# mLSTM cross-attention and a ternary FFN: heads laid out by head pair and evacuated bank by bank, one mean per weight, and the first half handed to the FFN two tiles at a time

## The chip, the cores and the metric

The kernel runs on one core of a Trainium2 chip. The metric is the time of one execution in device microseconds (us); smaller is better. The core has five engines that run their own instruction streams side by side and meet through semaphores: TensorE (PE, matrix products), VectorE (DVE), ScalarE (ACT), GpSimd (POOL) and SyncE (SP, which here only issues transfers).

## What is computed

The reference takes 16 sequences of 64 tokens with 256 features, `x`, and as many context tokens, `ctx`. Cut to what matters:

```python
q = layernorm(x); k = v = ctx                       # 16 heads of 16
ig, fg = gates(q, k, v)                             # per head and token
D = exp(log_D - max_log_D)                          # decay, lower triangle
C = (q k^T / 4) * D
h = C v / (max(|sum C|, exp(-max_log_D)) + 1e-6)
x = x + headnorm(h) * ln_scale                      # mean and variance per head
xn = layernorm(x)
def bitlinear(a, w):                                # activations to 8 bit, weights to -1, 0, 1
    a = rmsnorm(a); s = 127 / max|a|; r = 1 / mean|w|
    return (clip(round(a * s)) / s) @ (clip(round(w * r), -1, 1) / r)
out = x + bitlinear(silu(bitlinear(xn, w1)) * bitlinear(xn, w2), w3)
```

The three weights of the FFN have 1024 x 256 elements each; each is scaled by the mean of its absolute values, rounded and clipped inside the kernel.

## The kernel before

The 1024 tokens are eight tiles of 128 (two sequences each). They go through the attention in two halves of four tiles (`HALF`), and a chunk is one half with one pair of heads: `CHUNKS` is 16, chunks 0 to 7 the first half and 8 to 15 the second.

**The loop.** `for k in range(CHUNKS // 2)` is written once on each of PE, ACT and DVE and takes two chunks per turn. PE lays the log decay in PSUM (L993, L1004), ACT takes its exponential into `D` (L528, `decay`), DVE multiplies the scores by it into `C` (L816, `gated_scores`), PE multiplies `C` by the centred values `vbd` into banks 4 to 6 (L1040, `weighted_values`) and computes the next scores (L983). Each engine runs its own text in order, so everything else that is written into a turn stands between two steps of this pipeline. The place of a head pair in banks 4 to 6 is `at = tl * PAIRS + hp`: tile first, pair second, so all three banks are full only when all eight chunks of a half are through.

**The heads.** After chunk 7, ACT copies the three banks to `hs` (L503, `evacuate_heads`), squares them (L510); DVE works out the normaliser (L722 to L728), the variance (L734, L735) and its inverse root (L741 to L744, with ACT's L514 and L516 between); POOL multiplies `hs` by the scale of the layer norm into `hw` (L361, `scale_heads`); DVE multiplies that by the inverse deviation into `hn` (L751, `head_norm`); POOL adds the input into `x1` (L368, `residual`). The second half does the same after chunk 15.

**The weights.** ACT sums |w1| and |w2| (L494), DVE |w3| (L791, in turn 3); in turn 4 one product of PE (L1026) and L796 and L799 on DVE give all three means. POOL then takes their reciprocals (L335) and for each weight multiplies and rounds it into a scratch tile that lies over `vs` (L343, four pieces), subtracts the rounding constant into bf16 (L347, four pieces); DVE clips (L804). The order on POOL is written by hand: w1, `scale_heads(0)`, `residual(0)`, w2, w3, `centre_x(0)`, `quantise_x(0)`, `scale_heads(1)`, `residual(1)`.

**The FFN's input.** DVE takes layer statistics of a half's four tiles (L759 to L766, `statistics`), ACT (first half) or POOL (second, L378) subtracts the mean into `q`, POOL takes an inverse root (L380), DVE finds the largest magnitude (L773) and the scales (L775 to L783, `factors_x`; L778 ends the ones that the quantising needs), POOL and ACT quantise (L386, L572), PE transposes the four tiles (L1057, after ten products that keep it warm, L927), and ACT or DVE copies them out (L576, L808).

**The FFN.** Per tile PE computes both up projections (L1141, eight products), ACT the Silu (L588), DVE the product (L886) and its largest magnitude (L899), POOL the inverse root mean square (L402 to L405) and the quantising (L412), PE transposes and multiplies by w3 (L1113, L1126). `statistics(1)` and `factors_x(1)` of the second half stand in DVE's text after tiles 0 and 1.

**Transfers.** SP issues, in this order: x, ctx, the first half of v, two small ones, w1, w2, then (after a wait on POOL) `gd<-gparts` and four `gl<-gd` of the first half's gates, the second half of v, w3, the same five of the second half, and the outputs.

Of the kernel before, what the change touches and what calls it, by code (L numbers as in the profile page):

```python
# [30 lines left out]
P = 128  # L31
# [31 lines left out]
MEANS_AT = 4  # L63
# [25 lines left out]
def build(nc, x, ctxT, vpair, wgate, bgate, lnw, w1T, w2T, w3T, cf, cb, ch, cd, out):  # L89
# [3 lines left out]
    with ctx:  # L93
# [3 lines left out]
        def sem(name):  # L97
# [78 lines left out]
        wtmp = vs[:, :, :].rearrange("p n d -> p (n d)")  # L176
        minus_one = sb("minus_one", [P, 3])
# [13 lines left out]
            parts_ready nfm_ready nfmT_ready floor_ready floor_bound res_ready n2_ready wabs3_ready vzero_ready vmean_ready vbd0_ready vbd1_ready sel_ready  # L191
            mrows_laid mrows_ready L_ready D_ready qk_ready C_ready cv_done h_evac sq_ready lw_ready w_ready sw_ready
            hw_ready hn_ready lv_ready
            x1_ready z_ready centred0 centred1 ra_ready qx_ready xq_ready xT_ready xq0_act xT_laid xqT0_ready xqT1_ready c_ready
            wabs_ready wsum_laid wall_ready wmean_ready wscale_ready wq_laid wq_ready
# [7 lines left out]
        def pairs_of(c):  # L203

            bh = c // PAIRS
            for tl in range(HALF):
                for b2 in range(BPT):
                    yield tl, b2, bh * HALF + tl

# [9 lines left out]
        def _(sp):  # L219
# [11 lines left out]
            load_v(0)  # L231
            sp.dma_start(lnb[:, :], lnw.partition_broadcast(P)).then_inc(s["ld_ln"], 16)
# [31 lines left out]
        def _(pool):  # L264
# [29 lines left out]
            def centre_v(half):  # L294
                n = slice(half * B * PAIRS // 2, (half + 1) * B * PAIRS // 2)
                pool.wait_ge(s["vmean_ready"], half + 1)
                for c in range(n.start, n.stop, 2 * PAIRS):
                    m = slice(c, c + 2 * PAIRS)
                    last = g.tensor_tensor(vbd[S:, m, DV:DV + DH], vs[S:, m, :],  # L299
# [34 lines left out]
            pool.wait_ge(s["wmean_ready"], 1)  # L334
            g.tensor_tensor(wscale[:, :], wmean[:, :], minus_one[:, :], ALU.pow).then_inc(s["wscale_ready"], 1)  # L335
            pool.wait_ge(s["wscale_ready"], 1)

            def quantise_weights(n):

                wf, wq = ((w1f, w1q), (w2f, w2q), (w3f, w3q))[n]  # L340
                wq = wq[:, :, :].rearrange("p a b -> p (a b)")
                for c in range(0, JE * FF, PIECE):
# [78 lines left out]
            for i in range(TILES + LAG):  # L421
                if i < TILES:
                    inverse_rms(i)
                if i == 0:
                    centre_x(1)
# [769 lines left out]
```

## Time and profile before

| | us |
|---|---|
| median of 3 runs (lowest, highest) | 115.99 (114.58, 117.27) |
| the profiled execution | 116.07 |
| its span, first to last instruction | 114.3 |

The profiled execution's 116.07 us are its span of 114.3 and 1.77 that lie outside the trace. Mean granted TensorE clock is 0.893 of full speed. Times in rows count from the start of the span; a merged row stands for several instructions, and its second number runs from the first one's start to the last one's end. In square brackets stands how long the engine was idle before, and what released it.

### The profile page before, as it was taken

Reading aid. Unit: us, or ns where it says so; the run is one execution under the profiler, and the core shown is the slowest. Engines: PE = TensorE matmul, PEld = TensorE weight load, DVE = VectorE, ACT = ScalarE, POOL = GpSimd, SP = SyncE. Lnnn points to the kernel's source line nnn. Section 1 sums busy time; section 2 is a strip of 40 time slices with the busy share of each in tenths; the row PEclk is TensorE's granted clock in tenths of the full one; section 3 lists DMA queues with packets and bytes.
Section 4 is the critical chain, followed back from the end, with each engine's and each line's share of the span. In section 5 each row is a group of like instructions: output and inputs, shape, how many; then the busy total and the mean of one; then the engine's idle time right before and its main releaser. Section 6 shows DMA issues by size and latency. Waiting matters only on the chain.

```text
span 114.3 us, 3133 instructions
## 1 busy us (share of the span) xinstructions
PE 85.3 (75%) x1247; PEld 50.6 (44%) x1247; DVE 79.4 (69%) x201; ACT 61.3 (54%) x113; POOL 73.6 (64%) x123
## 2 busy tenths in 40 slices
PE   5969879699999999939700006996809798996980
PEld 2428637237866677625100003342303665655660
DVE  0078798483487958675540197889999779899950
ACT  0414879766676825500490034864806779979910
POOL 8810069970019589959999878286986466778740
PEclk9999999999999999996785555569996799999998
DMA  2999991387100000000000000000000000101134
GB/s 50 326 320 383 413 356 55 112 232 263 20 7 9 0 6 3 6 6 0 0 0 0 0 0 0 0 0 0 0 3 0 0 6 0 46 0 46 46 96 139
DMA packets 6642, 8.42 MB, mean 74 GB/s; under 512 B 1484, under 2 KB 5324, under 8 KB 6628
## 3 DMA queue, kind: packets, MB, share of 16 engines
q1 hardware_dynamic: 6016, 7.80, 20.1%
q10 hardware_dynamic: 612, 0.42, 1.5%
q8 instruction: 10, 0.16, 0.6%
q14 instruction: 4, 0.03, 0.1%
HBM read 6.97 MB, written 1.25 MB: 72 GB/s over the span
## 4 chain that ended last, share of the span: by engine, by line
POOL 29%; PE 26%; DVE 20%; DMA 11%; issue 6%; ACT 4%; SPq 2%; POOLq 0%; ACTq 0%; DVEq 0%
POOL vs L343 7%; DMA xs<-x 7%; PE bank L1141 7%; PE bank L983 4%; PE bank L1040 4%; DVE kbd L886 3%; DVE fs L899 3%; POOL x L368 3%; PE bank L1004 3%; PE bank L1126 3%; POOL hw L361 2%; PE bank L993 2%; DMA gd<-gparts 2%; POOL w3q L347 2%; POOL w2q L347 2%
## 5 line engine op out<-in xcount | busy, mean ns | idle before, releaser
L927 PE MATMUL bank<-warm 128*128 128x512 bf16 x67 | 20.0, 450 | 1.2 <-DVE warm L630 1.2
L816 DVE TENSOR_TENSOR C<-bank,D 128x512 f32<-128x512 f32 x16 | 10.3, 686 | 8.0 <-PE bank L983 5.8
L1141 PE MATMUL bank<-w1q,xqT 128*128 128x512 bf16 x32 | 11.2, 437 | 6.0 <-DVE kbd L886 4.3
L528 ACT ACTIVATE D<-bank 128x512 f32<-128x512 f32 x16 | 9.4, 596 | 8.1 <-PE bank L1004 7.8
L602 ACT ACTIVATE sq<-kbd 128x1024 f32<-128x1024 f32 x8 | 8.4, 1056 | 7.9 <-DVE kbd L886 7.9
L927 PEld LDWEIGHTS bank<-warm 128*128 128x128 bf16 x67 | 7.3, 113 | 10.9 <-issue 5.3
L886 DVE TENSOR_TENSOR kbd<-bank,D 128x512 f32<-128x512 f32 x16 | 10.5, 686 | 2.4 <-ACT D L588 2.2
L299 POOL TENSOR_TENSOR vbd<-vs,vsum 64x256 f32<-64x256 f32 x8 | 5.9, 762 | 8.9 <-DVE vsum L659 8.9
L588 ACT ACTIVATE D<-bank,ts 128x512 f32<-128x512 f32 x16 | 10.3, 679 | 1.5 <-PE bank L1141 1.4
L1141 PE MATMUL bank<-w2q,xqT 128*128 128x512 bf16 x32 | 11.1, 434 | 0.0
L1057 PE MATMUL bank<-id,xq 128*128 128x128 f16 x16 | 2.1, 312 | 12.0 <-POOL xq L386 12.0
L1040 PE MATMUL bank<-vbd,C 128*64 128x34 f32 x256 | 9.2, 226 | 1.9 <-DVE C L816 1.9
L1040 PEld LDWEIGHTS bank<-vbd,C 128*64 128x64 f32 x256 | 8.2, 138 | 3.7 <-DVE C L816 2.7
L899 DVE TENSOR_REDUCE fs<-kbd 128x1 f32<-128x1024 f32 x8 | 9.7, 1214 | 0.0
L983 PE MATMUL bank<-qT,kbd 32*64 32x64 f32 x512 | 9.3, 220 | 0.0
L1126 PE MATMUL bank<-w3q,hqT 128*128 128x256 bf16 x64 | 8.2, 273 | 1.0 <-DVE hqT L877 1.0
L368 POOL TENSOR_TENSOR x<-hn,xs 128x256 f32<-128x256 f32 x8 | 6.0, 777 | 4.2 <-DVE hn L751 4.2
L983 PEld LDWEIGHTS bank<-qT,kbd 32*64 32x64 f32 x512 | 8.2, 133 | 0.5 <-issue 0.2
L1141 PEld LDWEIGHTS bank<-w1q,xqT 128*128 128x128 bf16 x32 | 3.0, 107 | 10.7 <-DVE kbd L886 5.6
L1057 PEld LDWEIGHTS bank<-id,xq 128*128 128x128 f16 x16 | 1.7, 146 | 13.1 <-POOL xq L386 12.5
L412 POOL TENSOR_SCALAR hq<-kbd,fs 128x1024 f16<-128x1024 f32 x6 | 6.7, 1119 | 0.6
L1004 PE MATMUL bank<-mrows,gl 120*128 120x512 bf16 x16 | 6.0, 388 | 1.0 <-DMA gl<-gd 1.0
(132 smaller groups left out, 189.6 us busy)
## 6 DMA issues: line engine op xcount, KB each, us to landing
xs<-x SPq DMA_DIRECT2D x2, 512.0 KB, 6.4
kT<-ctxT SPq DMA_DIRECT2D x2, 512.0 KB, 7.7
vs<-vpair SPq DMA_DIRECT2D x2, 512.0 KB, 6.9
w1f<-w1T SPq DMA_DIRECT2D x1, 1024.0 KB, 11.7
w2f<-w2T SPq DMA_DIRECT2D x1, 1024.0 KB, 13.3
w3f<-w3T SPq DMA_DIRECT2D x1, 1024.0 KB, 7.8
out<-C SPq DMA_DIRECT2D x8, 128.0 KB, 1.8
gd<-gparts SPq DMA_DIRECT2D x2, 96.0 KB, 4.0
```

The costliest lines, as they stand in the source:

```text
L368: last = g.tensor_tensor(x1[:, bh * HALF + t, :], hn[:, t * H:(t + 1) * H, :].rearrange("p h d -> p (h d)"), xs[:, bh * HALF + t, :], ALU.add)
L528: a.activation(D[:, c % 3, :], bank[c % 2][:, :], ACT.Exp).then_inc(s["D_ready"], 1)
L588: a.activation(sil[:, f, :], bank[2 * f][:, :], ACT.Silu, scale=ts[:, 7, i:i + 1]).then_inc(s["sil_ready"], 1)
L816: v.tensor_tensor(C[:, c % 2, :], bank[2 + c % 2][:, :], D[:, c % 3, :], ALU.mult).then_inc(s["C_ready"], 1)
L886: v.tensor_tensor(hb[:, i % 4, f * 512:(f + 1) * 512], bank[2 * f + 1][:, :], sil[:, f, :], ALU.mult).then_inc(s["h_ready"], 1)
L899: link(v.tensor_reduce(fs[:, 4, i:i + 1], hb[:, i % 4, :], X, ALU.max, apply_absolute_value=True))
L927: mm(bank[b][:, :], warm[:, 0:P], warm[:, :], start=True, stop=True)
L983: last = mm(bank[2 + c % 2][h * S:(h + 1) * S, n * S:(n + 1) * S], kbd[r:r + GR, j, h, tok], qT[r:r + GR, j, tok], start=True, stop=True, ...
L1004: mm(bank[c % 2][:, :], gl[0:MROWS + GROWS, c, :], mrows[0:MROWS + GROWS, bh, :], start=False, stop=True, skip_group_check=True).then_inc( ...
L1040: last = mm(bank[4 + at // VBANK][b2 * S:(b2 + 1) * S, o:o + PR], C[:, c % 2, n * S:(n + 1) * S], vbd[:, vcol, :], start=True, stop=True)
L1126: last = mm(bank[Y_BANK[t % 2]][:, 0:E], hqT[:, t % 2, k * P:(k + 1) * P], w3q[:, k, :], start=(k == 0), stop=(k == JF - 1))
L1141: last = mm(bank[2 * f + n][:, :], xqT[:, i, j * P:(j + 1) * P], w[:, j, f * 512:(f + 1) * 512], start=(j == 0), stop=(j == JE - 1))
```

## The change

Heads are now placed pair first, tile second: a bank takes three pairs with all four tiles, so bank 4 is complete after chunk 2, bank 5 after chunk 5, bank 6 after chunk 7. Each bank is evacuated in the turn that fills it, and the heads' normaliser and squares go in two groups (banks 4 and 5, bank 6). The layout of a pair becomes two times 16 values and then two sums of weights. The normaliser's |sum| and its square move from DVE to ACT, the bounding of `floor` for both halves becomes one instruction.

Each weight has its own sum, mean and reciprocal: PE and DVE take w1's in turn 1, w2's in turn 2, w3's in turn 5; w3's sums move from DVE to ACT (turns 3 and 4). The reciprocal moves from POOL to DVE. POOL rounds a weight in place instead of through the tile over `vs`, so the second half of v can be loaded and centred before the loop.

The first half goes to the FFN in two groups of two tiles (`tile_groups`). For tiles 0 and 1, DVE takes statistics, centres and finds the largest magnitude in turn 6, ACT takes the inverse root, DVE and ACT quantise one tile each. Tiles 2 and 3 get their statistics behind the loop, centring on ACT before the FFN, and scales and quantising on DVE after tile 0 of the FFN. The second half stays one group: statistics after tile 1, scales after tile 2, quantising on ACT and POOL. The clip of w3 moves to DVE's text after tile 1.

On SP the second half of v is issued before w1, and w2 after the first half's gates.

POOL, from the centring of v to the FFN (`w1f`, `w2f`, `w3f` are the weights as loaded, `vs` the scratch tile over v). Before:

```order
L299 TENSOR_TENSOR vbd<-vs,vsum 64x16x16 x4
L308 TENSOR_TENSOR vbd<-vs,vsum 64x16x16 x4
L335 TENSOR_TENSOR wscale<-wmean,minus_one 128x3
L343 TENSOR_SCALAR vs<-w1f,wscale 128x512 x4
L347 TENSOR_SCALAR w1q<-vs 128x512 x4
L361 TENSOR_TENSOR hw<-hs,lnb 128x256 x4
L368 TENSOR_TENSOR x<-hn,xs 128x256 x4
L343 TENSOR_SCALAR vs<-w2f,wscale 128x512 x4
L347 TENSOR_SCALAR w2q<-vs 128x512 x4
L343 TENSOR_SCALAR vs<-w3f,wscale 128x512 x4
L347 TENSOR_SCALAR w3q<-vs 128x512 x4
L380 TENSOR_TENSOR ts<-ts,nhalf 128x4
```

The same stretch of POOL now:

```order
L314 TENSOR_TENSOR vbd<-vs,vsum 64x16x16 x4
L323 TENSOR_TENSOR vbd<-vs,vsum 64x16x16 x4
L354 TENSOR_SCALAR w1f<-w1f,wscale 128x512 x4
L364 TENSOR_SCALAR w1q<-w1f 128x512 x4
L354 TENSOR_SCALAR w2f<-w2f,wscale 128x512 x4
L364 TENSOR_SCALAR w2q<-w2f 128x512 x4
L375 TENSOR_TENSOR hw<-hs,lnb 128x384 x2
L375 TENSOR_TENSOR hw<-hs,lnb 128x256
L385 TENSOR_TENSOR x<-hn,xs 128x256 x4
L354 TENSOR_SCALAR w3f<-w3f,wscale 128x512 x4
L364 TENSOR_SCALAR w3q<-w3f 128x512 x4
L375 TENSOR_TENSOR hw<-hs,lnb 128x384 x2
```

The rounding of w2 has moved ahead of the first half's heads, that of w3 ahead of the second half's heads, and the inverse root of the FFN's input is no longer behind them.

DVE between the products of turns 5, 6 and 7 (L816 before, L909 now). Before:

```order
L816 TENSOR_TENSOR C<-bank,D 128x512 x2
L741 SCALAR_TENSOR_TENSOR ss<-ss,bank 128x64
L743 TENSOR_TENSOR ss<-ss,bank 128x64
L744 SCALAR_TENSOR_TENSOR bank<-ss,bank 128x64
L751 TENSOR_TENSOR hn<-hw,bank 128x1024
L816 TENSOR_TENSOR C<-bank,D 128x512 x2
```

Now, from `hn` of the first half in turn 5 to the last row ahead of turn 7's products, with the statistics, centring and largest magnitude of tiles 0 and 1 (`ts`, `q`) inside the loop:

```order
L827 TENSOR_TENSOR hn<-hw,bank 128x8x64 x2
L888 TENSOR_REDUCE wall<-bank 128x1
L890 TENSOR_SCALAR wmean<-wall 128x1
L892 RECIPROCAL wscale<-wmean 128x1
L897 TENSOR_SCALAR w2q<-w2q 128x2048
L909 TENSOR_TENSOR C<-bank,D 128x512 x2
L836 BN_STATS st<-x 128x6 x2
L839 BN_AGGR mv<-st 128x2 x2
L841 TENSOR_SCALAR ts<-mv 128x2
L842 TENSOR_SCALAR ts<-mv 128x2
L849 TENSOR_SCALAR q<-x,ts 128x256 x2
L859 TENSOR_REDUCE ts<-q 128x2
```

What stood behind the loop (four tiles' statistics) has moved between the products of turns 6 and 7, for two tiles.

ACT behind the last exponentials of the loop (`hs` evacuated heads, `sq` their squares, `xq` and `xqT` the quantised and the transposed input of the FFN, `ss` the normaliser and the variance). Before:

```order
L528 ACTIVATE D<-bank 128x512 x2
L565 ACTIVATE q<-x,ts 128x256 x4
L503 ACTIVATE hs<-bank 128x510 x2
L503 ACTIVATE hs<-bank 128x68
L510 ACTIVATE sq<-hs 128x1024
L572 ACTIVATE xq<-q,ts 128x256 x2
L576 ACTIVATE xqT<-bank 128x1024
L514 ACTIVATE ss<-ss 128x64
```

Now:


```order
L562 ACTIVATE ts<-ts 128x2
L530 ACTIVATE hs<-bank 128x408 x2
L541 ACTIVATE ss<-hs 128x48
L543 ACTIVATE sq<-hs 128x768
L573 ACTIVATE xq<-q,ts 128x256
L530 ACTIVATE hs<-bank 128x272
L541 ACTIVATE ss<-hs 128x16
L543 ACTIVATE sq<-hs 128x256
L548 ACTIVATE ss<-ss,norm_bias 128x48
L580 ACTIVATE xqT<-bank 128x512
L548 ACTIVATE ss<-ss,norm_bias 128x16
L553 ACTIVATE ss<-ss 128x64
```

The copy of the transposed tiles 0 and 1 (`xqT`, L580) now stands ahead of the last square of the second half's normaliser (L548). Behind these rows come the load of the Silu's table and the centring of tiles 2 and 3 (L567), and then the first Silu (L656).

The core of the diff:

```diff
+        def place(hp, tl):
+            return hp // HP_BANK, (hp % HP_BANK * HALF + tl) * PR
+        tile_groups = (slice(0, 2), slice(2, HALF), slice(HALF, TILES))
@@ SP
             load_v(0)
+            load_v(1)
...
             load_weight(w1f, w1T, "ld_w1")
+            lay_pieces(0)
             load_weight(w2f, w2T, "ld_w2")
-            lay_pieces(0)
-            load_v(1)
             load_weight(w3f, w3T, "ld_w3")
             lay_pieces(1)
@@ POOL
-            g.tensor_tensor(wscale[:, :], wmean[:, :], minus_one[:, :], ALU.pow).then_inc(s["wscale_ready"], 1)
+            def round_weights(n):
+                wf = (w1f, w2f, w3f)[n]
+                pool.wait_ge(s["wscale_ready"], n + 1)
+                for c in range(0, JE * FF, PIECE):
+                    last = g.tensor_scalar(wf[:, c:c + PIECE], wf[:, c:c + PIECE], wscale[:, n:n + 1], ROUND32,
+                                           ALU.mult, ALU.add)
+                last.then_inc(s["wround_ready"], 1)
-            quantise_weights(0)
+            round_weights(0)
+            lay_weights(0)
+            round_weights(1)
+            lay_weights(1)
             scale_heads(0)
             residual(0)
-            quantise_weights(1)
-            quantise_weights(2)
-            centre_x(0)
-            quantise_x(0)
+            round_weights(2)
+            lay_weights(2)
             scale_heads(1)
+            inverse_root(1)
             residual(1)
@@ ACT, in the loop
                 if k == 2:
+                    floor_of(1)
+                    evacuate_heads(0, 0)
+                    evacuate_heads(0, 1)
+                    square_heads(0, 0)
                 if k == 3:
+                    evacuate_heads(0, 2)
+                    square_heads(0, 1)
+                    square_normaliser(0, 0)
+                    weight_sum(4)
+                if k == 4:
+                    square_normaliser(0, 1)
                     inverse_head_deviation(0)
+                    weight_sum(5)
@@ DVE
+            def weight_mean(n):
+                dve.wait_ge(s["wsum_laid"], n + 1)
+                c = MEAN_COL + 2 * n
+                v.tensor_reduce(wall[:, n:n + 1], bank[6][:, c:c + 2], X, ALU.add).then_inc(s["wall_ready"], 1)
...
+                v.reciprocal(wscale[:, n:n + 1], wmean[:, n:n + 1]).then_inc(s["wscale_ready"], 1)
@@ DVE, behind the loop
             factors_x(0)
+            quantise_x(range(0, 1))
+            normaliser(1, 0)
+            normaliser(1, 1)
             head_variance(1)
+            statistics(1)
             inverse_scale(1)
             head_norm(1)
@@ DVE, in the FFN
                 if i == 0:
-                    statistics(1)
+                    largest_x(1)
+                    factors_x(1)
+                    quantise_x(range(2, HALF))
                 if i == 1:
-                    factors_x(1)
+                    clip_weights(2)
+                    statistics(2)
+                if i == 2:
+                    largest_x(2)
+                    factors_x(2)
@@ ACT, in the FFN
+                if i == 1:
+                    evacuate_xT(1)
...
+                if i == 2:
+                    quantise_x(range(HALF, HALF + 2))
@@ PE, in the FFN
-                    keep_warm(4, 6)
-                if i == HALF - 1:
+                    keep_warm((8, 4, 4)[i], 6)
+                if i == 1:
                     transpose_x(1)
+                if i == HALF - 1:
+                    transpose_x(2)
```

## Rows read from the trace of the kernel before

**Rows 1.** Busy time by stage; columns: window, length, engines' busy us (instructions), clock, DMA share, GB/s.

```profile
38.60:52.50 13.90, 11.98 (x335) 8.72 (x336) 10.66 (x23) 5.06 (x10) 10.67 (x17) 0.99 0.02 4
52.50:70.40 17.90, 4.82 (x18) 1.95 (x17) 7.90 (x27) 5.76 (x11) 16.40 (x25) 0.60 0.00 0
...
85.60:114.30 28.70, 23.20 (x178) 14.79 (x178) 22.46 (x53) 19.60 (x33) 17.33 (x31) 0.93 0.12 38
```

**Rows 2.** The chain that ended last, in order of time: start, length, what.

```profile
53.77 2.70 POOL vs L343 x4
...
64.25 1.03 POOL ts L380
...
70.46 3.61 PE bank L1141 x8
```

**Rows 3.** PE's timeline, turn 3 and behind the loop: start, us, operation, count, [idle before].

```profile
35.31 0.39 PE L1004 MATMUL bank<-mrows,gl 120*128 120x512 bf16 x1
...
51.13 1.33 PE L1040 MATMUL bank<-vbd,C 128*64 128x34 f32 x32 [1.92 <-DVE C L816]
52.40 3.89 PE L927 MATMUL bank<-warm 128*128 128x512 bf16 x10
68.31 1.03 PE L1057 MATMUL bank<-id,xq 128*128 128x128 f16 x8 [12.02 <-POOL xq L386]
```

**Rows 4.** POOL's timeline from the second centring of v to the residual.

```profile
33.96 2.37 POOL L299 TENSOR_TENSOR vbd<-vs,vsum 64x256 f32<-64x256 f32 x4 [8.75 <-DVE vsum L659]
...
46.53 2.62 POOL L361 TENSOR_TENSOR hw<-hs,lnb 128x256 f32<-128x256 f32 x4
50.55 3.22 POOL L368 TENSOR_TENSOR x<-hn,xs 128x256 f32<-128x256 f32 x4 [1.40 <-DVE hn L751]
```

**Rows 5.** DVE's timeline, turns 6 and 7 and the statistics behind them.

```profile
45.91 1.29 DVE L816 TENSOR_TENSOR C<-bank,D 128x512 f32<-128x512 f32 x2 [0.48 <-PE bank L983]
...
50.39 1.28 DVE L816 TENSOR_TENSOR C<-bank,D 128x512 f32<-128x512 f32 x2
...
53.81 1.41 DVE L759 BATCH_NORM_STATS2 st<-x 128x6 f32<-128x256 f32 x4 [1.29 <-POOL x L368]
```

**Rows 6.** SP's timeline of issues.

```profile
20.72 0.37 SPq L229 DMA_DIRECT2D vs<-vpair  x1
...
29.23 1.38 SPq L214 DMA_DIRECT2D gl<-gd  x4
```

**Rows 7.** Groups by form: line, engine, operation, shapes, count, busy us, mean ns, idle before.

```profile
L647 DVE TENSOR_SCALAR q<-xs,mv,rstd 128x256 f32<-128x256 f32 x8 | 2.8, 407 | 1.0 <-ACT rstd L455 1.0
...
L804 DVE TENSOR_SCALAR w1q<-w1q 128x2048 bf16<-128x2048 bf16 x1 | 0.9, 921 | 0.0
...
L588 ACT ACTIVATE D<-bank,ts 128x512 f32<-128x512 f32 x16 | 10.3, 679 | 1.5 <-PE bank L1141 1.4
...
L581 ACT ACT_TABLE_LOAD x1 | 1.3, 1283 | 0.0
...
L572 ACT ACTIVATE xq<-q,ts 128x256 f16<-128x256 f32 x2 | 0.9, 500 | 6.4 <-DVE ts L778 6.4
```

**Rows 8.** Timelines of DVE, POOL and PE in the first FFN tiles.

```profile
66.00 0.16 DVE L778 SCALAR_TENSOR_TENSOR ts<-ts 128x4 f32<-128x4 f32 x1
...
75.53 1.22 DVE L899 TENSOR_REDUCE fs<-kbd 128x1 f32<-128x1024 f32 x1
...
83.21 1.11 POOL L412 TENSOR_SCALAR hq<-kbd,fs 128x1024 f16<-128x1024 f32 x1
83.57 0.76 DVE L778 SCALAR_TENSOR_TENSOR ts<-ts 128x4 f32<-128x4 f32 x1
89.94 0.68 DVE L808 TENSOR_SCALAR xqT<-bank 128x1024 bf16<-128x1024 f16 x1
90.68 0.60 PE L1141 MATMUL bank<-w1q,xqT 128*128 128x512 bf16 x2 [0.60 <-DVE xqT L808]
91.12 0.59 PE L1141 MATMUL bank<-w2q,xqT 128*128 128x512 bf16 x2
```

More of the change, by code:

```diff
@@ new lines, in scale_heads @@
+                for b in range(VBANKS):
+                    n = bank_slots[b]
+                    hp = slice(b * HP_BANK, last_chunk[b])
+                    pool.wait_ge(s["h_evac"], VBANKS * bh + b + 1)
+                    last = g.tensor_tensor(hw[:, 2 * n.start:2 * n.stop, :].rearrange("p (q t h) d -> p q t (h d)", t=HALF, h=2),
+                                           hs[:, n, 0:2 * DH].rearrange("p (q t) e -> p q t e", t=HALF),
+                                           lnb[:, :].rearrange("p (q e) -> p q e", e=2 * DH)[:, hp, :].unsqueeze(2)
+                                           .to_broadcast([P, hp.stop - hp.start, HALF, 2 * DH]), ALU.mult)
@@ new lines, in inverse_root, with centre_last_x @@
+            def inverse_root(n):
+                ht = tile_groups[n]
+                pool.wait_ge(s["z_ready"], n + 1)
+                g.tensor_tensor(ts[:, 2, ht], ts[:, 1, ht], nhalf[:, 0:ht.stop - ht.start], ALU.pow
+                                ).then_inc(s["ra_ready"], 1)
+            def centre_last_x():
+                pool.wait_ge(s["z_ready"], 3)
+                for t in range(HALF, TILES):
+                    last = g.tensor_scalar(q[:, t, :], x1[:, t, :], 1.0, ts[:, 11, t:t + 1], ALU.mult, ALU.add)
+                last.then_inc(s["centred1"], 1)
@@ new lines, in head_norm, with of_tiles, statistics @@
+                for n in range(2):
+                    def of_tiles(ap):
+                        return ap.rearrange("p (q u g) d -> p u q g d", u=2, g=HALF)[:, n, :, :, :]
+                    scale = sm[:, 4, :].rearrange("p (q u g) -> p u q g", u=2, g=HALF)[:, n, :, :].unsqueeze(3)
+                    v.tensor_tensor(of_tiles(hn[:, :, :]), of_tiles(hw[:, :, :]),
+                                    scale.to_broadcast([P, PAIRS, HALF, DH]), ALU.mult).then_inc(s["hn_ready"], 1)
+            def statistics(n):
+                ht = tile_groups[n]
+                tiles = range(ht.start, ht.stop)
+                for t in tiles:
+                    dve.wait_ge(s["x1_ready"], t + 1)
@@ L767, in statistics, with centre_first_x @@
                                 ).then_inc(s["z_ready"], 1)
[L769 to L774 removed]
+                if n == 0:
+                    link(ins)
+            def centre_first_x():
+                for t in range(2):
+                    last = v.tensor_scalar(q[:, t, :], x1[:, t, :], ts[:, 11, t:t + 1], None, ALU.add)
+                link(last)
@@ L1055, in transpose_x @@
+                for t in range(ht.start, ht.stop):
                     for j in range(JE):
-                        o = (t * JE + j) * P
-                        last = tr(bk[:, o:o + P], xq[:, bh * HALF + t, j * P:(j + 1) * P], id16[:, :])
+                        o = ((t - ht.start) * JE + j) * P
+                        last = tr(bank16[(0, 4, 5)[n]][:, o:o + P], xq[:, t, j * P:(j + 1) * P], id16[:, :])
                 last.then_inc(s["xT_laid"], 1)
```

374 lines of the change are left out of this document (198 added, 176 removed).

## The prediction

> **What bounds the kernel now.** Look first at the busy time by stage. From 52.5 to 70.4 us PE is busy 4.8 of 17.9 us while POOL is busy 16.4 [rows 1]: the attention loop is over, the FFN has not begun, and one engine has nearly all the work. In the stage ahead of it, the second half of the loop, PE has 12.0 and DVE 10.7 of 13.9. In the last stage PE (23.2) and DVE (22.5) share 28.7 us. Then PE's timeline: its last product of the loop starts at 51.13, ten products of warming run to 56.3, and then PE is idle for 12.0 us until POOL has quantised the FFN's input [rows 3]. The chain in order of time says what POOL did instead: w2 and w3 from 53.77 on, and the inverse root for the FFN's input only at 64.25, though DVE had its statistics by about 56 [rows 2, 5]. So two weights, 64.25 - 53.77 = 10.5 us or 5.2 each, stand on the path between loop and FFN for no other reason than their place in POOL's text. Earlier POOL had time: it sat idle for 8.75 us, from 25.2 to 33.96, until the second half of v was summed [rows 4].
>
> **POOL after the change.** The reciprocal of a mean goes to DVE, and w1 and w2 need only means of their own, taken in turns 1 and 2 (about 30 and 33 us). With v loaded before the loop, POOL can start at 25.2: two centrings, each like the 2.4 [rows 4], to 29.9 or, with DVE beside them, a little over 30; w1 to 35.3, w2 to 40.6. `scale_heads(0)` has the same 1,024 elements in three instructions and costs 2.6 [rows 4], to 43.2; the four-dimensional pattern is not in the trace, and I bound it by nothing and by the same again, and take nothing. `hn` can start then; `residual(0)` takes 3.2 [rows 4]. w3 follows, from about 48.6 to 53.8, and `scale_heads(1)` to 56.4. All of that lies beside the loop and the warming. The 10.5 us are off the path, if nothing else ends as late.
>
> **What is late next: the loop.** DVE's text in turns 4 to 6 decides. Against before it loses the sums of |w3| and five normaliser steps, and gains clips of w1 and w2 (0.9 each at most [rows 7]), three short steps per mean, and in turn 4 a wait for ACT: the variance now needs ACT's square, which stands behind a sum of |w3| and two exponentials. Behind that wait stand the products of turn 5, and PE waits for those. I put the products of turn 6 at 47.2, 1.3 later than the 45.91 [rows 5] (bounds 0.3, PE's own extra work, and 2.5, both clips and the whole wait). From their end at 48.4 comes what stood behind the loop: statistics of two tiles (0.35 each [rows 5], and 0.5 for short steps), centring 2 x 0.4 [rows 7], the largest magnitude of 512 elements, half of 1.22 [rows 8], in all 2.65. The `hn` that delayed turn 7 before now lies in turn 5. So the products of turn 7 start at 51.1 instead of 50.39, and PE's last product ends 2.07 after that, as before [rows 3, 5]: 53.2 instead of 52.46, a loss of 0.7.
>
> **To the first product of the FFN.** The ten warming products stand in PE's text ahead of the transposes. They took 3.89 us behind a wait of 1.92, at a granted clock between the two levels (0.60 over that stage, of 1.2 and 2.4 GHz); at the high level one takes 0.22 (two starts 0.44 apart [rows 8]), ten 2.2. PE waits before turn 7's products again, so I take 3.9, to 57.1, and keep 2.2 for the range. They cover the scales of tiles 0 and 1 and their quantising on DVE and ACT (about 54.2), which so cost nothing; were the warming short, those would set the pace from about 55. Four transposes and half a copy are half of 70.46 - 68.31 = 2.15 [rows 2, 3]: the FFN can start at 58.2 against 70.46, 12.2 earlier.
>
> **To the end of tile 0.** Behind the copy ACT takes the last square of the second half's normaliser (0.2), DVE the variance (0.25); then DVE has statistics of two tiles (1.25), the inverse (0.75), `hn` (1.25, like the 1,024 elements in rows 8): 61.9. ACT has two short steps (0.5), the table load 1.28, one short, and two centrings at 0.5 [rows 7]: 61.65, then two Silus at 0.68 and DVE's product at 0.65 [rows 5]: 63.6. Tile 0's largest magnitude ends at 64.9. Before it was 75.53 + 1.22 = 76.75 [rows 8]: the gain is 11.9.
>
> **What is given back in the FFN.** From there to the copy of the second half's transposed tiles it was 89.94 + 0.68 - 76.75 = 13.9 [rows 8]. Now DVE has, in its order: largest magnitude (0.6), scales (1.4 to 2.0) and two quantisings (0.55 to 0.8) for tiles 2 and 3; product and maximum of tile 1 (3.0); the clip of w3 (0.7 to 0.9) and four tiles' statistics (2.1); tile 2 (3.0); largest magnitude of four tiles (1.2) and scales as far as L778 (0.8 to 1.4). That is 13.4 to 15.0. Before, statistics and scales of the second half alone stood there. Then comes a new wait: ACT quantises two tiles (2 x 0.5 less overlap) ahead of tile 3's Silus, 0.9 + 0.7 + 0.6, and DVE's product and copy, 1.3. In sum 16.9 to 18.5, taken as 17.6: 3.7 given back. The copy ends at 82.5 instead of 90.6.
>
> **The end.** Tiles 4 to 7 are as before, 114.3 - 90.6 = 23.7. The span is 82.5 + 23.7 = 106.2; with the 1.77 outside the trace 108.0, against 116.07 of the profiled execution, which is the median of 115.99 but for a tenth.
>
> **A rule weighed.** L778 took 0.16 in the first half and 0.76 in the second, where POOL's quantising ran from 83.21 to 84.32; L778 ended at 84.33, and w1's clip took 0.92 beside POOL's work [rows 7, 8]. The Trainium skill (SBUF — State Buffer, section "SBUF: two separate sides") says that VectorE instructions with two SBUF inputs or in a two-port mode and GpSimd share a port pair by an exclusive lock, held for the whole instruction, and the loser waits. These rows agree. That speaks against a change that keeps POOL busy beside DVE; it is the cause behind the second rival.
>
> **Transfers.** The second half's gates queued behind half of v and w3, 1.5 MB, and `gl` was issued 8.5 us after v was [rows 6]. Now w2 stands in v's place, 0.5 MB more: a third of 8.5 is 2.8, so 32.0, and with 1.4 for the four issues and some 1.7 to land, 35.1. PE needs them in turn 3, at 35.31 [rows 3] plus 0.4 of its own. I take nothing; if it is late it stops the loop, 1 to 2 us. The first half's gates have less ahead of them: 0 to 0.5 us gained, taken as none.
>
> **The rivals.**
> *Better covered (chance 0.12).* The clock stays up, warming takes 2.2, the short steps pipeline: 1.7 + 0.6 + 0.6 less: 105. For it: PE now waits only at turn 7. Against: so it did before.
> *DVE blocked by POOL (0.12).* From 30 us on POOL runs almost without a pause, and some 20 of DVE's instructions up to tile 3 are of the kinds that stood still in rows 7 and 8. At 0.2 to 0.3 each hidden or half hidden this is in my sums; at 0.5 or more on the path, 6 us are lost: 114, no measurable gain. Against: the loop's products and reductions did not stretch beside POOL.
> *A late transfer (0.1).* `gl` or w2 lands behind its use and stops turn 3 by 2: 110.
> *The clock stays down in the FFN (0.04), slower.* Eight up products took 3.61 at the low level after the long wait and take 1.76 at the high one [rows 2, 8]; with transposes and the last product doubled too, a tile needs about 6.2 of PE against DVE's pace of 3.5, 2.7 more per tile. Three tiles eat the gain; with four it is 2.7 over, and from then on slower: all eight would be 130. Against: in the last stage the clock was 0.93 under the same mix [rows 1].
> That w1 and w2 do not come early at all, because a mean is late, would leave one weight on the path: 108 + 5 = 113, counted with the second rival.
>
> **How the numbers follow.** The forecast, 108.0, has 0.62. Its own bounds are 104 (short warming, loop on time) and 111.5 (a slow pattern on POOL, 2.6, or the whole wait in turn 4). The range for 8 in 10 takes the better case and the late transfer in: 104.0 to 112.5. Half a chance of the second rival and the slower one lie outside. A measurement here can tell about 2%, or 113.7 to 118.3, from no change. Faster by more: 0.62 + 0.12 + 0.1 + 0.04 of the second rival = 0.88; within: 0.08; slower: 0.04.
>
> **What would show it.** PE's idle stretch behind the warming shrinks from 12 us to under 2, and the first up product starts at 57 to 59. POOL's rounding of w1 starts near 30, w2's ends near 41. DVE's products of turn 7 start near 51. DVE is nearly full from 58 to 82, and tile 3's first Silu waits behind ACT's quantising. It would be wrong if turn 7's products came after 53, if PE waited in turn 3 for `gl`, or if tiles 1 to 3 took over 19 us.

## The result and the profile after

| | before | after |
|---|---|---|
| median, us (lowest, highest, executions) | 115.5 (114.58, 117.27, 4) | 109.22 (108.55, 110.34, 4) |
| the profiled execution, us | 116.07 | 110.34 |
| its span, us | 114.3 | 108.3 |
| mean granted clock in it | 0.893 | 0.921 |

The ratio is 0.946, with an interval from 0.935 to 0.958: faster, by 6.3 us against 8.0 forecast, and inside the range. Ratios here are taken over executions within 1.5% of the fastest of their kernel, which leaves out the profiled one, the longest of the four (the other spans are 106.5 to 107.5), so its rows stand some 1 us above the median.

Busy time by stage of the kernel after; the columns are those of [rows 1].

```profile
53.00:58.00 5.00, 4.96 (x34) 2.43 (x32) 3.82 (x12) 1.55 (x6) 2.50 (x4) 0.61 0.00 0
58.00:70.00 12.00, 8.02 (x38) 3.40 (x39) 10.40 (x29) 8.75 (x18) 4.53 (x8) 1.00 0.00 1
70.00:84.00 14.00, 7.93 (x37) 3.14 (x35) 12.39 (x38) 6.54 (x12) 9.39 (x17) 0.76 0.00 1
84.00:108.30 24.30, 19.35 (x150) 12.66 (x148) 16.86 (x39) 15.54 (x26) 13.46 (x23) 0.92 0.13 44
```

The 17.9 us in which POOL had nearly all the work [rows 1] are gone. What lies between loop and FFN is some 5 us of PE's own warming and transposes, at the clock's lower level for most of the time (0.61), and DVE is then busy for nearly nine tenths of the time as far as 84. POOL's timeline after (start, us, operation, count, [idle before and releaser]):

```profile
30.22 2.69 POOL L354 TENSOR_SCALAR w1f<-w1f,wscale 128x512 f32<-128x512 f32 x4
...
35.35 2.70 POOL L354 TENSOR_SCALAR w2f<-w2f,wscale 128x512 f32<-128x512 f32 x4
38.13 2.37 POOL L364 TENSOR_SCALAR w2q<-w2f 128x512 bf16<-128x512 f32 x4
40.47 2.94 POOL L375 TENSOR_TENSOR hw<-hs,lnb 128x384 f32<-128x384 f32 x3
44.61 3.24 POOL L385 TENSOR_TENSOR x<-hn,xs 128x256 f32<-128x256 f32 x4 [1.20 <-DVE hn L827]
47.83 2.73 POOL L354 TENSOR_SCALAR w3f<-w3f,wscale 128x512 f32<-128x512 f32 x4
```

Before, w1 began here:

```profile
41.30 2.69 POOL L343 TENSOR_SCALAR vs<-w1f,wscale 128x512 f32<-128x512 f32 x4
```

So w1 begins 11 us earlier, and all three weights are done at 53, inside the loop. DVE's timeline after, from the products of turn 6 to the copy of the second half's transposed tiles:

```profile
46.50 1.27 DVE L909 TENSOR_TENSOR C<-bank,D 128x512 f32<-128x512 f32 x2
...
49.26 1.45 DVE L849 TENSOR_SCALAR q<-x,ts 128x256 f32<-128x256 f32 x2
50.74 0.69 DVE L859 TENSOR_REDUCE ts<-q 128x2 f32<-128x512 f32 x1
51.34 1.28 DVE L909 TENSOR_TENSOR C<-bank,D 128x512 f32<-128x512 f32 x2
52.54 0.48 DVE L868 TENSOR_TENSOR ts<-ts 128x2 f32<-128x2 f32 x1
53.06 0.89 DVE L869 TENSOR_SCALAR ts<-ts 128x2 f32<-128x2 f32 x1
...
58.89 0.22 DVE L806 SCALAR_TENSOR_TENSOR ss<-bank,ss 128x64 f32<-128x64 f32 x1 [1.93 <-ACT ss L548]
...
63.90 1.22 DVE L995 TENSOR_REDUCE fs<-kbd 128x1 f32<-128x1024 f32 x1
...
81.32 0.68 DVE L901 TENSOR_SCALAR xqT<-bank 128x1024 bf16<-128x1024 f16 x1
```

Turn 7's products start at 51.34 (50.39 before [rows 5]), tile 0's maximum ends at 65.12 (76.75 before, from [rows 8]), the copy ends at 82.00 (90.62). PE's timeline after, from turn 7's value products to tile 5 (L1253 up products, L1166 and L1225 transposes):

```profile
52.08 1.93 PE L1145 MATMUL bank<-vbd,C 128*64 128x34 f32 x32 [2.51 <-DVE C L909]
53.94 3.79 PE L1029 MATMUL bank<-warm 128*128 128x512 bf16 x10
57.57 0.39 PE L1166 MATMUL bank<-id,xq 128*128 128x128 f16 x4
58.65 0.60 PE L1253 MATMUL bank<-w1q,xqT 128*128 128x512 bf16 x2 [0.69 <-ACT xqT L580]
...
73.77 0.85 PE L1253 MATMUL bank<-w1q,xqT 128*128 128x512 bf16 x2 [2.24 <-DVE kbd L982]
74.41 1.06 PE L1253 MATMUL bank<-w2q,xqT 128*128 128x512 bf16 x2
...
79.86 0.61 PE L1166 MATMUL bank<-id,xq 128*128 128x128 f16 x8 [2.67 <-POOL xq L407]
...
82.06 1.03 PE L1253 MATMUL bank<-w1q,xqT 128*128 128x512 bf16 x2 [1.15 <-DVE xqT L901]
...
85.45 1.06 PE L1225 MATMUL bank<-id,hq 128*128 128x128 f16 x8
...
87.84 0.59 PE L1253 MATMUL bank<-w1q,xqT 128*128 128x512 bf16 x2
```

The first up product starts at 58.65 instead of 70.46 [rows 2]. Then look at the length of a row of two up products: 0.60 at 58.65, 1.06 at 74.41, behind an idle time of 2.24, 1.03 again at the start of tile 4 (82.06), and 0.59 at 87.84. In between the clock rose once: eight transposes take 0.61 at 79.86 and 1.06 at 85.45. The granted clock is 0.57 from 73.5 to 77.3, 0.98 from there to 79.8, and 0.52 from 82.0 to 87.9. Before, tile 4 started at 90.68 with 0.60 [rows 8]. So the gain stood at 8.6 when the copy of the second half's transposed tiles ended (90.62 - 82.00) and at 6.0 at the end of the span (114.3 - 108.3): 2.6 us went between these two points. The low level in tile 4 is called the dip below.

### The profile page after: what moved, and what is told of

Same layout as the page of the kernel before. It is cut to its first block, busy times and chain, and to the rows that moved or that the text cites. A ratio compares the mean times of both kernels' runs of the same rounds, so it can differ in the third digit from the quotient of the medians.

```text
span 108.3 us, 3192 instructions
## 1 busy us (share of the span) xinstructions
PE 87.3 (81%) x1255; PEld 51.9 (48%) x1255; DVE 82.0 (76%) x219; ACT 65.2 (60%) x129; POOL 70.2 (65%) x115
## 4 chain that ended last, share of the span: by engine, by line
PE 33%; DVE 30%; ACT 10%; DMA 10%; issue 6%; POOL 6%; SPq 1%; POOLq 1%; DVEq 0%; ACTq 0%
DMA xs<-x 7%; PE bank L1145 7%; PE bank L1029 6%; PE bank L1085 5%; PE bank L1253 5%; DVE kbd L982 5%; DVE fs L995 3%; PE bank L1106 3%; PE bank L1095 3%; DVE C L909 2%; DMA out<-C 2%; POOL hq L437 2%; POOL C L444 2%; DVE st L836 2%; DVE ts L859 2%
## 5 line engine op out<-in xcount | busy, mean ns | idle before, releaser
L1029 PE MATMUL bank<-warm 128*128 128x512 bf16 x71 | 20.5, 441 | 1.2 <-DVE warm L703 1.2
L1253 PE MATMUL bank<-w1q,xqT 128*128 128x512 bf16 x32 | 11.2, 436 | 5.9 <-DVE kbd L982 3.3
L909 DVE TENSOR_TENSOR C<-bank,D 128x512 f32<-128x512 f32 x16 | 10.3, 683 | 5.7 <-PE bank L1085 5.7
L1145 PE MATMUL bank<-vbd,C 128*64 128x34 f32 x256 | 10.1, 235 | 3.1 <-DVE C L909 3.1
L656 ACT ACTIVATE D<-bank,ts 128x512 f32<-128x512 f32 x16 | 10.4, 681 | 2.5 <-PE bank L1253 2.3
L1253 PE MATMUL bank<-w2q,xqT 128*128 128x512 bf16 x32 | 11.4, 443 | 0.0
L1145 PEld LDWEIGHTS bank<-vbd,C 128*64 128x64 f32 x256 | 9.0, 148 | 4.8 <-DVE C L909 3.9
L427 POOL TENSOR_SCALAR fs<-fs,ts 128x1 f32<-128x1 f32 x8 | 2.1, 264 | 12.4 <-ACT sq L672 12.3
L1238 PE MATMUL bank<-w3q,hqT 128*128 128x256 bf16 x64 | 8.9, 287 | 0.5 <-DVE hqT L973 0.5
L1253 PEld LDWEIGHTS bank<-w1q,xqT 128*128 128x128 bf16 x32 | 2.9, 105 | 10.3 <-DVE kbd L982 4.7
L1238 PEld LDWEIGHTS bank<-w3q,hqT 128*128 128x128 bf16 x64 | 6.2, 104 | 1.8 <-DVE hqT L973 0.9
L333 POOL TENSOR_SCALAR gparts<-gm 128x128 bf16<-128x128 f32 x2 | 0.6, 312 | 9.2 <-DVE gm L755 9.2
L709 DVE BATCH_NORM_STATS2 st<-xs 128x6 f32<-128x256 f32 x8 | 2.8, 413 | 4.8 <-DMA xs<-x 4.8
```

The source lines that it names most:

```text
L656: a.activation(sil[:, f, :], bank[2 * f][:, :], ACT.Silu, scale=ts[:, 7, i:i + 1]).then_inc(s["sil_ready"], 1)
L909: v.tensor_tensor(C[:, c % 2, :], bank[2 + c % 2][:, :], D[:, c % 3, :], ALU.mult).then_inc(s["C_ready"], 1)
L1029: mm(bank[b][:, :], warm[:, 0:P], warm[:, :], start=True, stop=True)
L1145: last = mm(bank[4 + b][b2 * S:(b2 + 1) * S, o:o + PR], C[:, c % 2, n * S:(n + 1) * S], vbd[:, vcol, :], start=True, stop=True)
L1238: last = mm(bank[Y_BANK[t % 2]][:, 0:E], hqT[:, t % 2, k * P:(k + 1) * P], w3q[:, k, :], start=(k == 0), stop=(k == JF - 1))
L1253: last = mm(bank[2 * f + n][:, :], xqT[:, i, j * P:(j + 1) * P], w[:, j, f * 512:(f + 1) * 512], start=(j == 0), stop=(j == JE - 1))
```

## The experiments

Every edit is to the kernel after, except where the kernel before is named. They were timed in three sets (1 to 4, 5 to 7, 8 to 10), in which the kernel before had medians of 115.91, 116.37 and 115.17; a ratio is against the kernel before of its own set.

**1. More warming in the FFN.** 12 instead of 4 idle products after tile 2, and 14 ahead of the second half's transposes.

```diff
-                    keep_warm((8, 4, 4)[i], 6)
+                    keep_warm((8, 4, 12)[i], 6)
...
                 if i == HALF - 1:
+                    keep_warm(14, 6)
                     transpose_x(2)
```

> The changed kernel with eight more warming products after tile 2's up products (12 instead of 4) and 14 new ones after tile 3's. Clock theory: in the changed kernel PE is idle 2.2 us before tile 3's up products and 2.7 before the second half's transposes, and from there tile 4's up products take 3.6 us instead of 1.75, its transposes and its down products also double; that is why the stretch from the copy of the second half's transposed tiles to the end is 26.3 us where the kernel before has 23.7. With PE fed, tile 4's up products take 1.75, the stretch is 23.7 to 24.3 and the time falls by 2 to 2.6, to about 107. Rival, ACT or DVE set the pace there and the clock is covered: the up products get faster, but the stretch stays at 25.5 to 26.3 and the time at 109.

Measured: 107.41 (106.94 to 108.67, 6 executions), ratio 0.933 [0.928, 0.939]. The slices' PEclk line and PE's timeline:

```profile
PEclk9999999999999999999557999999999999999998
```

```profile
81.60 0.60 PE L1253 MATMUL bank<-w1q,xqT 128*128 128x512 bf16 x2 [1.11 <-DVE xqT L901]
...
83.33 0.61 PE L1225 MATMUL bank<-id,hq 128*128 128x128 f16 x8
```

Behind the low stretch at the loop's end the clock no longer falls, tile 4 runs at 0.60 a row, and from the copy's end (80.86 + 0.68 = 81.54) to the end of the span it is 105.2 - 81.5 = 23.7 us, the number before, against 26.3 without the edit. The median is 1.8 under that of the kernel after, which was timed apart, and 1.4 under experiment 4 of the same set, where tile 4 is at the low level too (1.03 to 1.06 a row); the intervals of these two don't overlap.

Not all of the 2.6 us is the clock. DVE's last row, in the kernels before and after and here:

```profile
111.16 0.48 DVE L917 SCALAR_TENSOR_TENSOR C<-bank,ts,x 128x256 f32<-128x256 f32 x1 [0.48 <-PE bank L1126]
```

```profile
105.22 0.48 DVE L1019 SCALAR_TENSOR_TENSOR C<-bank,ts,x 128x256 f32<-128x256 f32 x1 [0.95 <-POOL C L444]
```

```profile
101.96 0.48 DVE L1019 SCALAR_TENSOR_TENSOR C<-bank,ts,x 128x256 f32<-128x256 f32 x1 [0.48 <-PE bank L1238]
```

From the copy's end to these rows it is 20.5, 23.2 and 20.4. In the kernel after, the row waits for POOL, and POOL waits 1.61 for an output transfer to land; PE's last product ends at 104.71 already, 0.5 earlier. So of the 2.7 between the first two, 2.2 are the clock and 0.5 is that transfer, and products that compute nothing buy the clock's part back.

**2. ACT's order behind the loop.** The copy of tiles 0 and 1 is put behind the second half's last square, inverse deviation and the table load.

```diff
-            evacuate_xT(0)
             square_normaliser(1, 1)
             inverse_head_deviation(1)
...
             a.activation(eab[:, 0, 0:1], eab[:, 1, 0:1], ACT.Silu).then_inc(s["act_chain"], 1)
+            evacuate_xT(0)
```

> The changed kernel with ACT's copy of the transposed tiles 0 and 1 moved behind the last square of the second half's normaliser, its inverse deviation and the load of the Silu's table. Theory, the new wait is ACT's place in its text: DVE stands idle 1.9 us until the copy is through; without it the variance comes at 57.0 instead of 58.9, tile 0's largest magnitude ends about 2 earlier, at 63, and the time falls by 1.5 to 2.2, to about 107.3. Rival, the first Silu waits for the copy, the up products and the centring in any case: tile 0 gains at most 0.7 and the time stays within 0.7 of 109.2.

Measured: 108.12 (107.71 to 109.58, 6), ratio 0.940 [0.933, 0.947]. DVE's variance (L806) came at 56.68 without a wait, but the first up product only at 59.51, and DVE's product then idled 1.29 for the Silu. Tile 0's maximum started at 62.89 instead of 63.90, in a profile whose loop was 0.37 earlier: about 0.6 gained. The wait moved from one side of the copy to the other, and most of it came back. The rival holds in these rows; the median lies between the two forecasts.

**3. Without POOL's rounding of w3.** Nothing multiplies, rounds or lays w3; its tile is filled with zeros early, so the down products multiply by zero.

```diff
-            round_weights(2)
-            lay_weights(2)
```

> The changed kernel without POOL's rounding of w3 (the third weight is left out: its ternary values are zero, laid down early by a fill), so POOL has nothing to do from 47.8 to about 50. Lock theory, DVE's short steps wait for POOL's instructions: in turns 6 and 7 the step that took 0.47 falls to 0.17, the two centrings from 1.45 to 0.65, and three of the scales from 0.48, 0.89 and 0.65 to under 0.2 each; turn 7's products start 1.0 to 1.3 earlier, at about 50.2, the FFN likewise, and the time falls by about 1, to 108.2. Rival, these steps take that long by themselves (small operands, first of a kind): nothing moves, and turn 7's products stay at 51.3.

Measured: 107.45 (104.99 to 110.76, 6). DVE's timeline (lines are lower by one here: L868 is L869 of the kernel after):

```profile
48.34 0.17 DVE L840 TENSOR_SCALAR ts<-mv 128x2 f32<-128x2 f32 x1
...
48.55 0.61 DVE L848 TENSOR_SCALAR q<-x,ts 128x256 f32<-128x256 f32 x2
49.20 0.69 DVE L858 TENSOR_REDUCE ts<-q 128x2 f32<-128x512 f32 x1
49.80 1.28 DVE L908 TENSOR_TENSOR C<-bank,D 128x512 f32<-128x512 f32 x2
...
51.49 0.17 DVE L868 TENSOR_SCALAR ts<-ts 128x2 f32<-128x2 f32 x1
```

With POOL quiet, the centring of two tiles takes 0.61 instead of 1.45, and a step on 128 x 2 elements 0.17 instead of 0.89; the reduction takes 0.69 either way. From the start of turn 6's products to that of turn 7's it is 3.71 instead of 4.84: POOL's rounding beside these steps costs 1.1 us on the path there. The time of the whole cannot be split so, since the executions scatter by more.

**4. POOL's old place for w2.** w2 is rounded behind the first half's residual again, and its clip moves behind tile 0's quantising.

```diff
             lay_weights(0)
-            round_weights(1)
-            lay_weights(1)
...
             scale_heads(0)
             residual(0)
+            round_weights(1)
+            lay_weights(1)
             round_weights(2)
```

> The changed kernel with POOL's rounding of w2 put back behind the first half's heads and residual (its clip on DVE then stands behind the loop). Theory, the gain is in what the FFN's first tiles no longer wait for, and POOL's weights now have slack: w2 is laid by about 53.5 and w3 by 58.5, the first up products still start at about 58.6, the second half's heads are scaled just in time at 60.7, and the time is 109 to 109.7. Rival, the place of w2 in POOL's text is itself worth its 5 us: the first up products move to 61 or later and the time to 112 to 114.

Measured: 108.84 (108.44 to 109.41, 6), ratio 0.946 [0.941, 0.952]; the first up product at 57.91 against 58.65. w2's early place is worth nothing by itself: once the FFN's input no longer stands behind the weights, POOL has slack (it waited 5.86 for the heads in this run) and w2 fits on either side.

**5. POOL's order alone, in the kernel before.** The rounding of w3 goes behind the second half's scaling of heads, and DVE's clip of w3 follows it into the FFN.

```diff
             quantise_weights(1)
-            quantise_weights(2)
             centre_x(0)
             quantise_x(0)
             scale_heads(1)
+            quantise_weights(2)
```

> The kernel before, with one thing of the change: on POOL the rounding of w3 is moved behind the first half's quantising (and behind the second half's scaling of heads), and VectorE's clip of w3 into the FFN's tile 1; the heads are still evacuated at one place, and all four tiles of the half are still made ready together. Theory (the order of POOL alone brings the FFN's start forward, but the second half then limits it): POOL ends w2 about 5.1 us before its 64.25, the first up product starts at 65.4 instead of 70.46; the rounding of w3, now between the second half's scaling and its residual, ends near 70.9, the residual near 73.7 instead of 76.4, so that the copy of the second half's transposed tiles gains only about 2.8; time 112.7 (111.5 to 114). Rival (the order of POOL was nearly the whole change): the copy comes 5 or more earlier, time 110 or below.

Measured: 113.73 (113.11 to 114.11, 4), ratio 0.990 [0.981, 0.998]. POOL's timeline, and DVE's copy:

```profile
58.87 1.03 POOL L380 TENSOR_TENSOR ts<-ts,nhalf 128x4 f32<-128x4 f32 x1
...
65.12 2.71 POOL L343 TENSOR_SCALAR vs<-w3f,wscale 128x512 f32<-128x512 f32 x4
...
70.37 2.77 POOL L368 TENSOR_TENSOR x<-hn,xs 128x256 f32<-128x256 f32 x4
...
86.16 0.68 DVE L808 TENSOR_SCALAR xqT<-bank 128x1024 bf16<-128x1024 f16 x1
```

The inverse root comes 5.4 earlier than in [rows 2], the first up product at 64.67, 5.8 earlier. But the residual of the second half ends at 73.1, only 3.3 earlier, the copy at 86.8, 3.8 earlier. A start of the FFN brought forward by 5.8 left about 1% of the time (0.2 to 1.9): what limits next is the second half. Here its residual stands behind w3: DVE's `hn` is done at 67.4, but POOL comes to the residual at 70.37 (61.77 in the kernel after). An order with w3 behind that residual was not run.

**6. The first half's heads evacuated at one place.** All three banks in turn 3, the first normaliser in turn 4.

```diff
                 if k == 2:
                     floor_of(1)
-                    evacuate_heads(0, 0)
-                    evacuate_heads(0, 1)
-                    square_heads(0, 0)
                 if k == 3:
+                    evacuate_heads(0, 0)
+                    evacuate_heads(0, 1)
                     evacuate_heads(0, 2)
+                    square_heads(0, 0)
```

> The changed kernel, with the first half's heads evacuated and squared at one place, after the last bank is done in turn 3, and the first of the two normalisers moved to turn 4. Theory (the bank by bank evacuation is worth what it takes off VectorE's and ScalarE's chain in turn 4): ScalarE's squares end near 39.5 instead of 38.1, VectorE's chain to the normalised heads is 1.2 us later (L827 from 45.0 instead of 43.85), the products of turns 6 and 7 about 1.2 later, first up product 59.8 instead of 58.65, time 110.4. Rival (POOL, which is busy with w2 until 40.5 and scales the heads until 43.4, sets the time of the heads anyhow): first up product within 0.4 of 58.65, time 109.2.

Measured: 112.16 (110.74 to 113.2, 4), ratio 0.973 [0.959, 0.986]. DVE's and PE's timelines:

```profile
44.68 1.27 DVE L827 TENSOR_TENSOR hn<-hw,bank 128x512 f32<-128x512 f32 x2
```

```profile
44.22 1.93 PE L1145 MATMUL bank<-vbd,C 128*64 128x34 f32 x32 [0.52 <-DVE C L909]
46.08 1.99 PE L1085 MATMUL bank<-qT,kbd 32*64 32x64 f32 x64
```

`hn` starts 0.83 later, not 1.2: sign right, size two thirds. The first up product comes at 62.18, not 59.8, and the rest of the 2.9 us of the median was not in the theory either: right there the clock falls, and turn 5's value products take 1.93 instead of the 1.26 they took in the kernel after; turns 6 and 7 go on at that level. All four executions have a mean clock of 0.876 to 0.891, against 0.92 or more for those of the kernel after. But the edit isn't needed for the fall: experiment 7, which leaves the loop as it is, shows it too in its profile:

```profile
43.06 1.78 PE L1145 MATMUL bank<-vbd,C 128*64 128x34 f32 x32 [0.46 <-DVE C L909]
```

Whether the small wait makes the fall more frequent is not shown, so neither is how much of the 2.9 us the place of the evacuation is worth.

**7. Four warming products behind the loop instead of ten**, on top of experiment 1.

```diff
-            keep_warm(10, 1)
+            keep_warm(4, 1)
             transpose_x(0)
```

> The kernel with more warming products in the FFN (the first experiment), and 4 instead of 10 warming products between the loop's last products and the transposes of the first two tiles. In the changed kernel's profile the quantised tiles are there at 55.56 while the warming ends at 57.6. Theory (those products only delay the transposes): transposes at 55.7, first up product at 57.2 instead of 58.65, the activation table 1.5 earlier too, all later stages 1.5 earlier, time 105.9. Rival (the warming is needed: with less of it the first tiles' products run at the clock's lower level, 1.05 us a row of two instead of 0.60): tile 0's maximum is no earlier than 63 to 64, time 107.4 to 109.

Measured: 106.83 (105.31 to 108.29, 6), ratio 0.924 [0.912, 0.936]. PE's and DVE's timelines:

```profile
58.42 1.04 PE L1253 MATMUL bank<-w1q,xqT 128*128 128x512 bf16 x2 [0.69 <-ACT xqT L580]
```

```profile
58.66 0.23 DVE L806 SCALAR_TENSOR_TENSOR ss<-bank,ss 128x64 f32<-128x64 f32 x1 [1.44 <-ACT ss L548]
```

From the end of tile 0's quantising (55.83) the up product came 2.6 later instead of 3.1, and at the lower level, as the rival said (in this profile the clock was low from turn 5 on, but experiment 8 shows the same rows behind a loop that was low in turn 7 only). Tile 0's maximum started at 63.68, against 63.45 in experiment 1; its quantising had ended 0.8 later (55.04 there), so 0.6 of the 1.5 of the theory was gained. DVE still sat behind ACT's square, and that behind the copy. The times of the two overlap.

**8. That square ahead of the copy**, on top of 7.

```diff
-            evacuate_xT(0)
             square_normaliser(1, 1)
+            evacuate_xT(0)
```

> The last experiment's kernel (more warming products in the FFN, 4 instead of 10 before the first transposes), and on ScalarE the second half's second square of the normaliser ahead of the copy of the first transposed tiles. Theory (with the short warming, tile 0 no longer waits for TensorE but for the second half's chain: VectorE's head variance sat 1.44 behind that square, which sat behind the copy): the idle before the head variance falls to about 0.4, the table load and the first gate activation come 0.6 earlier, tile 0's maximum ends 0.6 earlier (63.0 plus 1.2), time 106.2, 2.8% under the changed kernel. Rival (tile 0 hangs on the table load and on ScalarE's two centrings in front of the first gate activation, which the copy sets): maximum within 0.2 of 63.68, time 106.8.

Measured: 106.16 (104.86 to 107.0, 6), ratio 0.913 [0.906, 0.920]. DVE's timeline:

```profile
56.64 0.23 DVE L806 SCALAR_TENSOR_TENSOR ss<-bank,ss 128x64 f32<-128x64 f32 x1
...
62.16 1.22 DVE L995 TENSOR_REDUCE fs<-kbd 128x1 f32<-128x1024 f32 x1
```

The wait of 1.44 is gone, and tile 0's maximum starts 1.5 earlier, 0.7 of it because this profile's quantising was earlier already (54.80 against 55.48). The theory holds in these rows; the time is 0.7 under that of experiment 7, which the spread of both doesn't tell from nothing.

**9. Warming in the loop's last gap**, on top of 8.

```diff
                     scores(k + 1)
+                if k == 6:
+                    pe.wait_ge(s["D_ready"], CHUNKS)
+                    keep_warm(6, 1)
```

> The kernel of the run before, and six warming products after the scores of turn 6, where TensorE waits 2.5 for VectorE's products of turn 7. Theory (the clock is at its lower level at the loop's end because TensorE idles there, and it takes this into the FFN): the value products of turn 7 take 1.13 instead of 1.93, the warming, the transposes and tile 0's up products run at the high level (0.6 a row instead of 1.05), first up product about 57, tile 0's maximum 0.3 to 0.8 earlier, time 105.5. Rival (the level falls there anyway, in turn 5 already in some profiles, or TensorE isn't what tile 0 waits for): tile 0 and time as in the run before, within 0.3.

Measured: 105.70 (105.14 to 107.19, 6), ratio 0.918 [0.913, 0.924]. PE's timeline:

```profile
51.82 1.26 PE L1145 MATMUL bank<-vbd,C 128*64 128x34 f32 x32 [1.10 <-DVE C L909]
...
57.24 0.60 PE L1256 MATMUL bank<-w1q,xqT 128*128 128x512 bf16 x2 [1.48 <-ACT xqT L580]
...
59.01 1.06 PE L1256 MATMUL bank<-w2q,xqT 128*128 128x512 bf16 x2
```

The clock part of the theory holds in the loop, with value products at 1.26 instead of 1.93, and for half of tile 0: its first row takes 0.60 instead of 1.03, but behind the two waits ahead of it, 1.31 and 1.48, the level falls again and the last row takes 1.06. And the up product starts no earlier than in 8 (57.08), since it waits for ACT's copy, and the two times overlap. Runs 8 and 9 are the best versions, 3% under the kernel after.

**10. The kernel after once more.**

> The changed kernel once more, beside the others: 109.2. Theory (its tail is long because the clock falls to its lower level around tile 3's end): the granted clock again shows a dip between 70 and 88, the tile 4 up products take about 1.05 a row, and from the end of the copy of the second half's transposed tiles to the end of the span it is 25.5 to 26.5. Rival (the dip was of that one execution): no dip, tail 23.7, time 107.5 in the profiled run.

Measured: 110.05 (107.54 to 110.70, 4). The slices' PEclk line and PE's timeline:

```profile
PEclk9999999999999999998558999997555899999999
```

```profile
82.07 1.03 PE L1253 MATMUL bank<-w1q,xqT 128*128 128x512 bf16 x2 [0.34 <-DVE xqT L901]
```

```profile
103.80 0.48 DVE L1019 SCALAR_TENSOR_TENSOR C<-bank,ts,x 128x256 f32<-128x256 f32 x1 [0.47 <-PE bank L1238]
```

The dip is there again, and from the copy's end to the end of the span it is 108.2 - 82.0 = 26.2, as forecast, but partly by luck. To DVE's last row it is 21.8, 1.3 more than before (20.5); another 1.3 lie behind that row, where the span goes on for 3.9 instead of 2.7, with one output transfer that took 3.7 to land. So the dip cost 1.3 in this execution and 2.2 in the first. Of the four executions three had spans of 107.9 to 108.6 at a mean clock of 0.921, and one had 105.7 at 0.968: the clock's course is not the same in each execution. Spans differ for other reasons as well, 106.5 to 108.3 at 0.92 in the first four.

## Why the prediction was right, and where it was off

| step | predicted | measured |
|---|---|---|
| POOL's w1 starts, w2 ends, heads scaled | 30 and a little, 40.6, 43.2 | 30.22, 40.50, 43.41 |
| POOL's w3 | 48.6 to 53.8 | 47.8 to 53.0 |
| products of turn 6 | 47.2 | 46.50 |
| steps between turn 6 and 7 | 2.65 | 3.57 |
| products of turn 7 | 51.1 | 51.34 |
| PE's last loop product ends | 53.2 | 54.0 |
| first up product | 58.2 | 58.65 |
| tile 0's maximum ends | 64.9 | 65.12 |
| copy of the second half ends | 82.5 | 82.0 |
| from there to the end of the span | 23.7 | 26.3 |
| span | 106.2 | 108.3 |

**The mechanism was right.** POOL's order was the bound, the weights fitted under the loop, and most of 12.2 us were gained at the start of the FFN (11.8). Giving back 3.7 on the way to the copy was near too: 11.6 at tile 0's maximum less 8.6 at the copy is 3.0. Experiments 4 and 5 sharpen it: it matters that the FFN's input no longer stands behind the weights, not where w2 went instead, and with only w3 out of its way, and put in front of the second half's residual, 5.8 us of earlier start left about 1%. What handing over two tiles at a time adds to the order on POOL is not shown: no run takes it back.

**The term that was mis-sized is the end:** "Tiles 4 to 7 are as before, 114.3 - 90.6 = 23.7." It measured 26.3: 2.2 of the difference is the clock, 0.5 an output transfer on which POOL waited. A term taken over from before brought its clock along unsaid. Before, tile 4 ran at the high level; now it meets the dip. The prediction had a price, 2.7 for a tile at the low level, and used it only for a rival in which all tiles pay; behind the copy, tile 4 does. Experiment 1 shows it by taking the dip away; in experiment 10 it came back, smaller.

**Two smaller errors cancelled.** The steps between the products of turns 6 and 7 took 0.9 longer than 2.65. Experiment 3 shows why: without POOL's rounding beside them they shrink by 1.1. The forecast put most of these steps at the durations of rows in which POOL did not stand in the way, and so kept for a rival what was a term of the sum. The Trainium skill (SBUF — State Buffer, section "SBUF: two separate sides") has a rule for it, an exclusive lock on the port pair that VectorE and GpSimd share. Experiment 3 agrees with it. Against that, turn 6 came 0.7 earlier than forecast. The loop itself began 0.85 earlier than before, the first log decay at 21.34 instead of 22.19, where "0 to 0.5 us gained, taken as none" was said of the gates; that this carried through to turn 6 is likely, not shown.

**The transfer that was feared did not come late.** `gl` of the second half was to be issued at 32.0. SP's timeline of the kernel after:

```profile
29.16 1.39 SPq L230 DMA_DIRECT2D gl<-gd  x4
```

That is 29.16 against 29.23 in [rows 6]; w2 in v's place cost nothing there, and PE's first product with it came at 34.97 without a wait.

## What to carry to other kernels

A stretch that is taken over "as before" keeps its durations only if it keeps its clock: look what TensorE does just ahead of it, and where the dip of the clock will lie once the work ahead has moved. Where an engine's order is the bound, look how far behind the next stage stands; bringing the FFN's start forward by 5.8 left about 1% here, where the second half's residual came only 3.3 earlier; the whole change brought the one forward by 11.8 and the other by 11.9, and gave 5%. Steps of a fraction of a microsecond on VectorE, placed beside a busy GpSimd, should be counted at what they take there, up to 0.9 for one of 0.17.

## What was not expected of the hardware

- Dummy products pay: 22 more of them, in two gaps of the FFN, took 1.4 to 1.8 us off the median (experiment 1), and six in the loop's last gap held the high level into the first rows of tile 0 (experiment 9), though they did not shorten the time measurably.
- The granted clock differs between executions of one kernel on one chip: in experiment 10 three spans at 0.921 and one at 0.968, 2.2 us shorter or more. What part of that is the clock is not shown.
- Of the instructions on DVE beside POOL, those on 128 x 2 elements lost most for their size (0.17 to 0.89), while the loop's products from PSUM kept their 1.28 and the reduction its 0.69 (experiment 3).
